# A two-layer graph network on one core: the last row tile of layer 2 as a group of its own, and x loaded after the fourth gather

## The chip, the cores and the metric

One core of one Trainium2 chip runs the whole program. The metric is device time in microseconds (us). The kernel before has a median of 527.46 us over 3 runs (526.98 to 530.27).

## The reference, cut to what matters

There are N = 3125 nodes with D = 128 features and E = 103125 edges, sorted by destination.

```python
# layer 1: mean over incoming and over outgoing edges, a root product, residual, layer norm
mean_in  = segment_sum(x[src], dst, N) / maximum(deg_in, 1)[:, None]
mean_out = segment_sum(x[dst], src, N) / maximum(deg_out, 1)[:, None]
x1 = layernorm(x + 0.5 * (mean_out @ W_out.T + b_out) + 0.5 * (mean_in @ W_in.T + b_in)
               + x @ W_root.T + b_root)
# layer 2: graph attention with self loops, residual, layer norm
h = x1 @ W_gat
e = leaky_relu((h @ att_src)[src] + (h @ att_dst)[dst], 0.2)
w = exp(e - segment_max(e, dst)[dst])
out = layernorm(x1 + segment_sum(h[src] * w / segment_sum(w, dst)[dst], dst, N) + bias)
```

## The kernel before, in words

The edge lists become a dense N x N matrix of edge counts, 25 row tiles of 125 nodes, and both layers are dense products with it. There are five stages.

**Prelude (0 to 37 us).** The sync queue (SP) loads dst, then x, then the weights and bias rows; ScalarE's queue loads src. VectorE makes a key of each edge (`flat`), ScalarE's queue stores them to DRAM (`flat_keys`), and GpSimd fetches them back as five gathers of windows (L530), each of which needs a start index from VectorE (L843 to L847). VectorE turns each window into keys (L872 to L875), TensorE transposes them, ScalarE saves them (`save_keys`, L625). VectorE then counts the valid edges and writes `flag` (L888); every engine reads it and branches into `fast`.

x is also split into three bf16 parts whose sum is x to f32 precision. ScalarE makes the first (L606, all of x in one instruction), VectorE the rest x - first (L865, `X1`), ScalarE the second from it (L633), VectorE the third (L960, a fifth in each step of tile 0).

**Count tiles (38 to 330 us).** Tile t has five steps g; step number n = 5t + g. In each VectorE makes one-hot rows (`onehots`, L902, double buffered), TensorE multiplies them to counts (`build`, L1410, one PSUM bank, so a build waits until the one before it is evicted), and ScalarE evicts (`at_evict`, L644). From tile 1 on TensorE also does `sum_in` of the tile before with the three parts of x (L1420), from tile 4 on `sum_out` (L1433). From tile 1 on VectorE adds up degrees (L913, L915); from tile 2 on ScalarE adds degrees of the turned tile (L651). SP stores each tile to DRAM and transposes it back. In this stage stands also the root product x @ W_root in five parts: `root_transposes` (L1369) and `root_products` (L1377) on TensorE, `root_x` (L615) and `root_h` (L620) on ScalarE. The table `ROOT_AT` says after which build each part stands. No scheduler is at work: each engine executes in the order in which the code is written.

**Tail of layer 1 and projections (330 to 373 us).**

**Layer 2 (373 to 516 us).** Five groups of five row tiles. For each group and each of the 25 column blocks h, VectorE makes a block of weights for five row tiles (L1090, ten buffers `Vs`), and TensorE multiplies each with `H` (L1547, f32, so two passes a product), into five slots of one PSUM bank pair.

**Finish of a group.** `row_group` divides, adds the residual and takes statistics (L1054 to L1066), GpSimd takes the power -1/2 (L546), `normalize_group` applies it (L1072), and SP stores five tiles in two transfers. For groups 0 to 3 this stands within the next group's blocks; for the last group nothing stands behind it.

Of the kernel before, what the change touches and what calls it, by code (L numbers as in the profile page):

```python
# [7 lines left out]
def gnn_resnorm_kernel(nc, x, src, dst, W_in, b_in, W_out, b_out, W_root, b_root,  # L8
# [46 lines left out]
    ROOT_AT = {(0, 1): 0, (0, 3): 1, (1, 1): 2, (1, 3): 3, (2, 1): 4, (2, 3): 5}  # L55
# [23 lines left out]
    with ctx:  # L79
# [48 lines left out]
        ident_b = sb("ident_b", [P, P], bf16)  # L128
# [50 lines left out]
        fin5 = [S[0][:, b * 5 * D:(b + 1) * 5 * D].rearrange("p (i d) -> p i d", i=5) for b in range(2)]  # L179
        a_row = sums_out  # L180
# [53 lines left out]
        YT = [bank[1][:, 0:512], bank[1][:, 512:1024]]  # L234
        HP = [bank[3][0:P, 0:512], bank[3][0:P, 512:1024]]
        WA = bank[1][:, 0:2]
        VT = bank[3][0:1, 1022:1024]

# [14 lines left out]
        s_ld = {k: sem("loaded_" + k) for k in ("dst", "next", "src", "w", "att", "rows", "x")}  # L253
# [66 lines left out]
        s_parts = sem("x_parts_step")  # L320
# [23 lines left out]
        s_v = sem("weight_block_ready")  # L344
        s_vused = sem("weight_block_used")
# [82 lines left out]
        def _(sp):  # L428
# [3 lines left out]
            by_rows(sp, X[:, :, :], xv, s_ld["x"])  # L432
# [5 lines left out]
            for k, r in enumerate((b_in, b_out, b_gat, b_root)):  # L438
                sp.dma_start(bc[:, k, :], r.rearrange("(a d) -> a d", a=1).broadcast_to([P, D])).then_inc(s_ld["rows"], 16)

            sp.wait_ge(s_flag, 1)

            def fast():
# [11 lines left out]

                def store(g):
                    sp.wait_ge(s_gfin, g + 1)
                    by_rows(sp, out[g * 625:(g + 1) * 625, :].rearrange("(i p) d -> p i d", p=P), fin5[g % 2], s_res[g % 2])

                for n in range(5 * NG):  # L460
                    g, c = n // 5, n % 5
                    if n >= RING:
                        sp.wait_ge(s_v, 5 * (n - RING + 1))
                    sp.dma_start(chunk[n % RING].rearrange("p i h d -> p i (h d)"),
                                 counts_t[5 * g:5 * g + 5, :, c * 640:(c + 1) * 640].rearrange("i p x -> p i x")
                                 ).then_inc(s_load[n % RING], 16)
# [4 lines left out]
                sp.wait_ge(s_res[0], 32 * 3)  # L471
# [40 lines left out]
        def _(pool):  # L512
# [24 lines left out]
            def fast():  # L537
                for i in range(4):
                    pool.memset(at[i][:, :, P:128], 0.0).then_inc(s_atpad, 1)
                for c in range(len(QUADS)):  # L540
                    pool.wait_ge(s_ve5, c + 1)
                    ge(pool, s_y5a, c - 1)
                    pool.tensor_tensor(rstd4[c % 2][:, :], ve4[c % 2][:, :], mhalf[:, 0:4], ALU.pow).then_inc(s_rs5, 1)  # L543
                for g in range(NG):
                    pool.wait_ge(s_gve, g + 1)
                    pool.tensor_tensor(rstd[:, :], ve5[:, :], mhalf[:, 0:5], ALU.pow).then_inc(s_grs, 1)  # L546

            def general():
# [5 lines left out]
                pool.wait_ge(s_parts, 3)  # L554
# [41 lines left out]
        def _(act):  # L596
# [8 lines left out]
            act.wait_ge(s_ld["x"], 32)  # L605
            act.activation(X3[:, :, 0, :], X[:, :, :], ACT.Copy).then_inc(s_parts, 1)  # L606
# [21 lines left out]

            for g in range(G):
                save_keys(g)  # L630
                if g == 2:
                    act.wait_ge(s_parts, 2)
                    act.activation(X3[:, :, 1, :], X1[:, :, :], ACT.Copy).then_inc(s_parts, 1)  # L633
            act.wait_ge(s_flag, 1)

            def fast():
# [16 lines left out]
                for t in range(T + LAG):  # L653
                    for g in range(NG):
                        if t < T:
                            at_evict(t, g)
                        if (t, g) in ROOT_AT:
# [142 lines left out]
        def _(dve):  # L800
# [52 lines left out]
            chain.add(V.tensor_copy(ident_b[:, :], ident[0:P, 0:P]))  # L853
# [9 lines left out]
            dve.wait_ge(s_ld["x"], 32)  # L863
            dve.wait_ge(s_parts, 1)
            V.tensor_tensor(X1[:, :, :], X[:, :, :], X3[:, :, 0, :], ALU.subtract).then_inc(s_parts, 1)  # L865
# [28 lines left out]
            def fast():  # L894
# [55 lines left out]

                V.tensor_copy(Wa_wide[:, :], Wa[:, 1:2].broadcast_to([D, P])).then_inc(s_wide, 1)
                onehots(0)
                for t in range(T + LAG):
                    for g in range(NG):
                        onehots(NG * t + g + 1)
                        if t == 0:
                            h = slice(5 * g, 5 * g + 5)
                            if g == 0:
                                dve.wait_ge(s_parts, 3)
                            ins = V.tensor_tensor(X3[:, h, 2, :], X1[:, h, :], X3[:, h, 1, :], ALU.subtract)  # L960
                            if g == NG - 1:
                                ins.then_inc(s_parts, 1)
                        elif t <= T:
# [84 lines left out]
                def row_group(g):  # L1048

                    o = bank[g % 4][0:P, 0:5 * FS5].rearrange("p (i x) -> p i x", i=5)  # L1050
                    f = fin5[g % 2]
                    dve.wait_ge(s_vused, T * (g + 1))
                    ge(dve, s_res[g % 2], 32 * (g // 2))
                    fchain(V.tensor_scalar(rden5[:, :], o[:, :, D], DEN_EPS, None, ALU.add))  # L1054
                    fchain(V.reciprocal(rden5[:, :], rden5[:, :]))  # L1055
                    for i in range(5):
# [3 lines left out]
                    for i in range(5):  # L1060
                        fchain.add(V.bn_stats(st6[:, i, :], f[:, i, :]))  # L1061
                    fchain.wait()
                    for i in range(5):
                        fchain.add(V.bn_aggr(mv[:, i, :], st6[:, i, :]))  # L1064
                    fchain.wait()
                    V.tensor_scalar(ve5[:, :], mv[:, :, 1], EPS, None, ALU.add).then_inc(s_gve, 1)  # L1066

                def normalize_group(g):
                    f = fin5[g % 2]
                    dve.wait_ge(s_grs, g + 1)  # L1070
                    for i in range(5):
# [3 lines left out]
                for n in range(T * NG):  # L1075
# [14 lines left out]
                    V.scalar_tensor_tensor(out=Vs[n % SLOTS], in0=a_row[0:P, g * 625:(g + 1) * 625]  # L1090
                                           .rearrange("p (i d) -> p i d", i=5), scalar=p_big[:, h:h + 1],
                                           in1=c[0:P, :, hh, 0:P], op0=ALU.max, op1=ALU.mult).then_inc(s_v, 1)
# [4 lines left out]
                row_group(NG - 1)  # L1097
                normalize_group(NG - 1)
# [242 lines left out]
        def _(pe):  # L1341
# [52 lines left out]

            for g in range(G):
# [8 lines left out]
            def fast():  # L1404
# [38 lines left out]
                for t in range(T + LAG):  # L1443
                    for g in range(NG):
                        if t < T:
                            build(NG * t + g)
                        if (t, g) in ROOT_AT:
                            j = ROOT_AT[t, g]
                            if j:
# [3 lines left out]
                        if 1 <= t <= T:  # L1453
                            if (t, g) == (1, 0):
                                pe.wait_ge(s_parts, 4)
# [78 lines left out]
                for n in range(T * NG):  # L1534
# [11 lines left out]
                    for i in range(5):  # L1546
                        ins = M.matmul(bank[g % 4][0:P, i * FS5:i * FS5 + D + 1], Vs[n % SLOTS][:, i, :], H[:, h, :],  # L1547
                                       start=False, stop=(h == T - 1 and i in (2, 4)))
                    ins.then_inc(s_vused, 1)

            def general():
                for j in range(T // 5):
# [144 lines left out]
```

## Time and profile before

| | |
|---|---|
| median of 3 runs | 527.46 us |
| profiled execution: its own time, span | 528.43 us, 526.5 us |
| TensorE matmul busy | 470.2 us (89%) |
| VectorE busy | 457.2 us (87%) |
| ScalarE busy | 228.8 us (43%) |
| GpSimd busy | 27.8 us (5%) |
| mean granted TensorE clock | 0.961 of full speed |

The page's PEclk row is below full speed only in the first four of its 40 slices, in one slice after 370 us and in the last. TensorE's busy row is 9 in nearly all slices between 80 and 520 us; in the first 52 us it is 2, 3, 3 and 7. Times in the timeline and the chain are counted from the span's start.

### The profile page before, as it was taken

To read this page: it belongs to the slowest core of one execution; us is meant where nothing else is said; L and a number is where in the kernel's file an instruction comes from. 1 tells how busy PE (TensorE), PEld (TensorE's weight loads), DVE (VectorE), ACT (ScalarE), POOL (GpSimd) and SP (SyncE) were. 2 spreads that over 40 slices of the span, in tenths; PEclk is the share of its full clock that TensorE was granted. 3 is DMA by queue.
4 is the path that set the end of the run, shared out by engine and by line. 5 is a ranking of instruction groups with operands and counts; after the bars stand their busy time and mean duration, and the time that the engine had idled before them with its cause. 6 is when DMAs were issued, how large, how long until landed. Compare 5 with 4: busy or idle time off the path is not lost. (4 is left out here: it accounts for less than half of the span.)

```text
span 526.5 us, 12537 instructions
## 1 busy us (share of the span) xinstructions
PE 470.2 (89%) x5277; PEld 400.4 (76%) x5277; DVE 457.2 (87%) x798; ACT 228.8 (43%) x510; POOL 27.8 (5%) x39
## 2 busy tenths in 40 slices
PE   2337999889989999999999999999799999999992
PEld 1216987677777878777887876586699999999992
DVE  5969899999999989989989995785888989898943
ACT  1244697666666656666666673136930000000000
POOL 2420000000000000000000000121000101010100
PEclk9857999999999999999999999999799999999997
DMA  9311466546546466554565552006254644636101
GB/s 193 83 29 62 128 158 187 159 128 173 141 133 181 127 169 131 142 180 135 154 131 156 152 165 63 1 14 237 65 188 126 182 155 129 209 107 208 49 1 29
DMA packets 109742, 67.91 MB, mean 129 GB/s; under 512 B 82718, under 2 KB 105981, under 8 KB 109681
## 3 DMA queue, kind: packets, MB, share of 16 engines
q1 hardware_dynamic: 108890, 65.58, 44.8%
q8 instruction: 44, 0.72, 0.6%
q10 hardware_dynamic: 310, 0.83, 0.5%
q0 software_dynamic: 480, 0.64, 0.5%
q14 instruction: 18, 0.14, 0.1%
HBM read 24.07 MB, written 22.49 MB: 88 GB/s over the span
## 5 line engine op out<-in xcount | busy, mean ns | idle before, releaser
L902 DVE TENSOR_TENSOR window_space<-iota_b,window_space 128x2560 bf16<-128x2560 bf16 x125 | 185.5, 1484 | 3.3 <-PE bank L1410 3.0
L1547 PEld LDWEIGHTS bank<-H,AT 125*125 125x125 f32 x1250 | 141.1, 190 | 0.7 <-issue 0.2
L1547 PE MATMUL bank<-H,AT 125*125 125x129 f32 x1250 | 141.0, 276 | 0.0
L644 ACT ACTIVATE AT<-bank 128x625 bf16<-128x625 f32 x125 | 88.3, 707 | 95.4 <-PE bank L1410 95.2
L1420 PE MATMUL bank<-AT,parts 125*128 125x125 bf16 x1875 | 123.6, 218 | 0.6 <-ACT sums_in L667 0.6
L1090 DVE SCALAR_TENSOR_TENSOR AT<-sums_out,p_big,AR 125x625 f32<-125x625 f32 x125 | 102.4, 866 | 9.8 <-PE bank L1547 8.3
L1420 PEld LDWEIGHTS bank<-AT,parts 125*128 125x128 bf16 x1875 | 106.5, 97 | 2.2 <-issue 1.2
L1410 PEld LDWEIGHTS bank<-window_space 128*128 128x128 bf16 x1250 | 70.1, 99 | 44.3 <-issue 21.9
L1410 PE MATMUL bank<-window_space 128*128 128x125 bf16 x1250 | 81.8, 212 | 16.9 <-DVE window_space L902 15.4
L1433 PE MATMUL bank<-AR,parts 125*128 125x500 bf16 (+1 forms) x252 | 58.4, 354 | 0.1
L915 DVE TENSOR_TENSOR all_rc<-all_rc,AT 125x625 uint16<-125x625 uint16 x120 | 57.7, 481 | 0.6 <-ACT AT L644 0.6
L1433 PE MATMUL bank<-S,parts 125*128 125x500 bf16 (+1 forms) x189 | 44.8, 354 | 0.0
L651 ACT ACTIVATE AR<-AR 125x625 bf16<-125x625 bf16 x60 | 43.0, 717 | 0.0
L651 ACT ACTIVATE S<-S 125x625 bf16<-125x625 bf16 x45 | 32.2, 716 | 0.0
L1433 PEld LDWEIGHTS bank<-AR,parts 125*128 125x128 bf16 x252 | 21.3, 98 | 13.2 <-DVE sums_out L936 0.3
L936 DVE TENSOR_TENSOR sums_out<-sums_out,bank 128x500 f32<-128x500 f32 (+1 forms) x42 | 25.8, 613 | 5.3 <-PE bank L1433 5.1
L543 POOL TENSOR_TENSOR rstd<-ve,mhalf 125x4 f32<-125x4 f32 x7 | 7.7, 1097 | 314.0 <-DVE ve L1000 314.0
L1433 PEld LDWEIGHTS bank<-S,parts 125*128 125x128 bf16 x189 | 15.9, 98 | 10.1
L948 DVE SCALAR_TENSOR_TENSOR X<-bank,deg_in,H 125x128 f32<-125x128 f32 x25 | 8.6, 349 | 13.6 <-PE bank L1441 13.6
L1433 PE MATMUL bank<-X,parts 125*128 125x500 bf16 (+1 forms) x84 | 20.1, 354 | 0.0
L546 POOL TENSOR_TENSOR rstd<-ve,mhalf 125x5 f32<-125x5 f32 x5 | 8.0, 1605 | 153.2 <-DVE ve L1066 153.2
L1349 PE MATMUL bank<-AT 125*125 125x512 bf16 (+1 forms) x20 | 5.9, 478 | 9.8 <-DVE AT L832 9.8
(156 smaller groups left out, 350.5 us busy)
## 6 DMA issues: line engine op xcount, KB each, us to landing
counts_t<-AT SPq DMA_DIRECT2D x25, 800.0 KB, 3.4
AR<-counts_t SPq DMA_DIRECT2D x25, 800.0 KB, 4.8
X<-in_x_dram SPq DMA_DIRECT2D x1, 1400.0 KB
out_dram<-S SPq DMA_DIRECT2D x5, 280.0 KB
S<-in_src_dram ACTq DMA_DIRECT2D x1, 360.9 KB
S<-in_dst_dram SPq DMA_DIRECT2D x1, 360.9 KB
flat_keys<-S ACTq DMA_DIRECT2D x1, 360.9 KB
AR<-counts_t SPq DMA_TRANSPOSE x12, 5.5
```

Source lines behind the costliest of these rows:

```text
L546: pool.tensor_tensor(rstd[:, :], ve5[:, :], mhalf[:, 0:5], ALU.pow).then_inc(s_grs, 1)
L644: act.activation(at[t % 4][:, :, g * w:(g + 1) * w].rearrange("p h (w l) -> p h w l", l=WN), slots(BP, 128).rearrange("p w (l h) -> p h w ...
L651: act.activation(a, a, ACT.Copy, accum_out=deg_part[:, t * NG + g:t * NG + g + 1]).then_inc(s_ar, 1)
L902: V.tensor_tensor(all_hots[:, n % 2].rearrange("p i w k h -> p (i w) k h"), iota_b[:, :, :].rearrange("p (a k) h -> p a k h", a=1).broadca ...
L915: ins = V.tensor_tensor(deg_sum16[:, h, :], deg_sum16[:, h, :], at[t % 4][0:P, h, 0:P], ALU.add)
L936: ins = V.tensor_tensor(sums_out[:, c0:c0 + w], sums_out[:, c0:c0 + w], o, ALU.add)
L948: V.scalar_tensor_tensor(out=X1[:, t, :], in0=MI[t % 2], scalar=deg_in[:, t:t + 1], in1=H[:, t, 0:D], op0=ALU.mult, op1=ALU.add).then_inc( ...
L1090: V.scalar_tensor_tensor(out=Vs[n % SLOTS], in0=a_row[0:P, g * 625:(g + 1) * 625] .rearrange("p (i d) -> p i d", i=5), scalar=p_big[:, h:h ...
L1410: ins = M.matmul(BP[:, w * 128 + FIRST[h]:w * 128 + P], col_hot[:, n % 2, w, :, h], row_hot[:, n % 2, w, FIRST[h]:P, h], start=(h == 0), s ...
L1420: ins = M.matmul(AI[:, 0:P], X3[:, h, j, :], at[t % 4][0:P, h, 0:P], start=(h == 0 and j == 0), stop=(h == T - 1 and j == 2))
L1433: ins = M.matmul(OP[m % 2][:, 0:w], X3[:, t, j, :], ar[t % TURNED][0:P, 4 * c:4 * c + w // P, 0:P], start=(t == lo and j == 0), stop=(t == ...
L1547: ins = M.matmul(bank[g % 4][0:P, i * FS5:i * FS5 + D + 1], Vs[n % SLOTS][:, i, :], H[:, h, :], start=False, stop=(h == T - 1 and i in (2, ...
```

## The change

The loads of x leave their place at the head of the sync queue. They now stand at the end of the prelude's loads, behind a wait for the fourth gather, as tiles 0 to 11 and tiles 12 to 24. VectorE's two subtractions are gone. For each of seven groups of up to four tiles TensorE puts x - first part into PSUM (an f32 product of x with the identity and a bf16 product of the first part with minus the identity), ScalarE rounds it to the second part, TensorE adds minus the second part, and ScalarE rounds that to the third. These steps stand in tile 0 and the first steps of tile 1 (`PARTS_AT`); the five root parts move later, from steps (0,1) to (2,3) to steps (1,3) to (3,3).

In layer 2 the last group's blocks are four tiles wide, the 25 products of the last tile follow behind them into a PSUM bank of its own, and the finish and the store are done once for four tiles and once for the last.

```diff
-    ROOT_AT = {(0, 1): 0, (0, 3): 1, (1, 1): 2, (1, 3): 3, (2, 1): 4, (2, 3): 5}
+    ROOT_AT = {(1, 3): 0, (2, 0): 1, (2, 2): 2, (2, 4): 3, (3, 1): 4, (3, 3): 5}
+    HI_TILES = 12
+    PARTS_AT = {(n // NG, n % NG): n for n in range(NC + 1)}
...
 # sync queue
-            by_rows(sp, X[:, :, :], xv, s_ld["x"])
...
+            sp.wait_ge(s_win[G - 2], 16)
+            by_rows(sp, X[:, 0:HI_TILES, :], xv[:, 0:HI_TILES, :], s_ld["x"])
+            by_rows(sp, X[:, HI_TILES:T, :], xv[:, HI_TILES:T, :], s_ld["x_last"])
...
-                store(NG - 1)
+                store_last(NG, 0, 4)
+                store_last(NG + 1, 4, 5)
...
 # ScalarE
+            def first_part(lo, hi):
+                act.wait_ge(s_ld["x_last" if lo else "x"], 32)
+                act.activation(X3[:, lo:hi, 0, :], X[:, lo:hi, :], ACT.Copy).then_inc(s_parts, 1)
...
+            def second_part(c):
+                act.wait_ge(s_diff, c + 1)
+                act.activation(X3[:, slice(*QUADS[c]), 1, :], rest_of(c), ACT.Copy).then_inc(s_mid, 1)
...
+            def third_part(c):
+                act.wait_ge(s_rest, c + 1)
+                act.activation(X3[:, slice(*QUADS[c]), 2, :], rest_of(c), ACT.Copy).then_inc(s_lo, 1)
...
 # VectorE
-            V.tensor_tensor(X1[:, :, :], X[:, :, :], X3[:, :, 0, :], ALU.subtract).then_inc(s_parts, 1)
...
-                            ins = V.tensor_tensor(X3[:, h, 2, :], X1[:, h, :], X3[:, h, 1, :], ALU.subtract)
...
+                    if g == NG - 1:
+                        V.scalar_tensor_tensor(out=V_one[:, h, :], in0=a_row[0:P, N - P:N], scalar=p_big[:, h:h + 1],
+                                               in1=c[0:P, 4, hh, 0:P], op0=ALU.max, op1=ALU.mult).then_inc(s_v1, 1)
...
-                row_group(NG - 1)
-                normalize_group(NG - 1)
+                row_group(NG - 1, 0, 4)
+                normalize_group(NG - 1, 0, 4)
+                row_group(NG - 1, 4, 5)
+                normalize_group(NG - 1, 4, 5)
...
 # TensorE
+            def less_first_part(c):
+                lo, hi = QUADS[c]
+                pe.wait_ge(s_parts, 1 if hi <= HI_TILES else 2)
+                ge(pe, s_lo, c - 3)
+                o = REST[c % 4][:, 0:(hi - lo) * D]
+                M.matmul(o, ident[0:P, 0:P], X[:, lo:hi, :], start=True, stop=False)
+                M.matmul(o, minus_ident_b[:, :], X3[:, lo:hi, 0, :], start=False, stop=True).then_inc(s_diff, 1)
...
+            def less_second_part(c):
+                lo, hi = QUADS[c]
+                pe.wait_ge(s_mid, c + 1)
+                M.matmul(REST[c % 4][:, 0:(hi - lo) * D], minus_ident_b[:, :], X3[:, lo:hi, 1, :], start=False, stop=True,
...
+                for h in range(T):
+                    pe.wait_ge(s_v1, h + 1)
+                    M.matmul(ONE[:, 4 * FS5:4 * FS5 + D + 1], V_one[:, h, :], H[:, h, :],
+                             start=(h == 0), stop=(h == T - 1)).then_inc(s_vused, 1)
```

ScalarE in tile 0, before, from the branch on the flag:

```order
L403 COMPARE_AND_BRANCH
L644 ACTIVATE AT<-bank 128x25x25 [waits window_counts_built] x2
L615 ACTIVATE x5T<-bank 128x500 [waits tail_xT_transposed]
L616 ACTIVATE x5T<-bank 128x125
L644 ACTIVATE AT<-bank 128x25x25 [waits window_counts_built] x2
```

The same place now (L674 is the eviction, L655 the second part, L647 the first part, L659 the third):

```order
L413 COMPARE_AND_BRANCH
L674 ACTIVATE AT<-bank 128x25x25 [waits window_counts_built]
L655 ACTIVATE parts<-bank 125x4x128 [waits x_less_first_part_in_PSUM]
L647 ACTIVATE parts<-X 125x13x128 [waits loaded_x_last]
L655 ACTIVATE parts<-bank 125x4x128 [waits x_less_first_part_in_PSUM]
L674 ACTIVATE AT<-bank 128x25x25 [waits window_counts_built]
L659 ACTIVATE parts<-bank 125x4x128 [waits x_less_two_parts_in_PSUM]
L655 ACTIVATE parts<-bank 125x4x128 [waits x_less_first_part_in_PSUM]
L674 ACTIVATE AT<-bank 128x25x25 [waits window_counts_built]
```

The eviction of the second build now stands behind three other instructions, one of which waits for the last load of x; from then on two roundings stand between two evictions.

TensorE between the first two builds of tile 0 now (L1463 is a build, L1439 the f32 product with the identity, L1440 and L1445 the bf16 products with minus the identity):

```order
L1463 MATMUL bank<-window_space 128x75
L1439 MATMUL bank<-X,ident 125x512 [waits x_first_parts_made]
L1440 MATMUL bank<-parts,minus_ident_b 125x512
L1439 MATMUL bank<-X,ident 125x512 [waits x_first_parts_made]
L1440 MATMUL bank<-parts,minus_ident_b 125x512
L1463 MATMUL bank<-window_space 128x125 [waits onehots_ready,AT_group_ready]
```

Before, the two builds followed each other with nothing between.

VectorE at the end of layer 2 now (L1128 is the last tile's block; L1087 to L1099 `row_group`, L1105 `normalize_group`):

```order
L1128 SCALAR_TENSOR_TENSOR S<-sums_out,p_big,AR 125x125
L1087 TENSOR_SCALAR rden<-bank 125x4 [waits result_stored0,weight_block_used]
L1088 RECIPROCAL rden<-rden 125x4 [waits row_group_finish_step]
...
L1105 TENSOR_SCALAR S<-S,mv,rstd 125x128 [waits row_group_rstd]
L1105 TENSOR_SCALAR S<-S,mv,rstd 125x128 x3
L1087 TENSOR_SCALAR rden<-bank 125x1 [waits weight_block_used]
L1088 RECIPROCAL rden<-rden 125x1 [waits row_group_finish_step]
...
L1105 TENSOR_SCALAR S<-S,mv,rstd 125x128 [waits row_group_rstd]
```

The finish of five tiles has become one of four tiles and one of a single tile; the second can start only when the first has left VectorE.

## Rows read from the trace of the kernel before

**Rows 1.** Timeline of the prelude: start us, us, engine, line, operation, idle before
```profile
12.98 0.77 ACTq L418 DMA_DIRECT2D flat_keys<-S  x2
18.89 1.41 POOL L530 DMA_INDIRECT AT<-flat_keys,AR  x1 [15.47 <-DMA flat_keys<-S]
...
21.36 3.48 DVE L865 TENSOR_TENSOR X<-X,parts 125x3200 f32<-125x3200 f32 x1
22.23 3.69 POOL L530 DMA_INDIRECT AT<-flat_keys,AR  x1 [0.30 <-issue]
...
27.75 1.21 POOL L530 DMA_INDIRECT AT<-flat_keys,AR  x1 [0.30 <-issue]
...
31.64 0.35 DVE L872 TENSOR_SCALAR AT<-AT,AR 125x256 f32<-125x256 f32 x1
...
36.83 0.15 DVE L888 TENSOR_TENSOR flag<-total 1x1 int32<-1x1 f32 x1
```

**Rows 2.** DMA busy tenths, 0 to 40 us in slices of 1 us; issues of the page
```profile
DMA  0469999999999995321003420013322000000000
...
counts_t<-AT SPq DMA_DIRECT2D x25, 800.0 KB, 3.4
```

**Rows 3.** Timeline: the first one-hot rows, then builds number 5, 10 and 20
```profile
38.16 2.88 DVE L902 TENSOR_TENSOR window_space<-iota_b,window_space 128x2560 bf16<-128x2560 bf16 x2
...
49.74 0.64 PE L1410 MATMUL bank<-window_space 128*128 128x125 bf16 x10 [1.45 <-DVE window_space L902]
...
62.37 0.66 PE L1410 MATMUL bank<-window_space 128*128 128x125 bf16 x10
...
80.37 0.64 PE L1410 MATMUL bank<-window_space 128*128 128x125 bf16 x10 [0.33 <-DVE window_space L902]
```

**Rows 4.** Windows of TensorE alone: us, busy (instructions), granted clock, DMA share, GB/s
```profile
44.00:45.00 1.00, 0.48 (x6) 0.50 0.00 0
45.00:46.00 1.00, 0.54 (x11) 0.99 0.00 0
...
53.00:54.00 1.00, 1.00 (x6) 0.50 0.00 0
```

**Rows 5.** Timeline: an eviction, a rounding from PSUM; root product, root transposes, sum_in of tile 2
```profile
40.76 0.72 ACT L644 ACTIVATE AT<-bank 128x625 bf16<-128x625 f32 x1 [5.67 <-PE bank L1410]
...
43.68 0.59 ACT L615 ACTIVATE x5T<-bank 128x500 f32<-128x500 f32 x1 [0.39 <-PE bank L1369]
...
64.32 1.33 PE L1377 MATMUL bank<-WrT,x5T 128*125 128x128 f32 x10
...
65.49 0.70 PE L1369 MATMUL bank<-ident,X 125*128 125x125 f32 x5
...
66.02 0.99 PE L1420 MATMUL bank<-AT,parts 125*128 125x125 bf16 x15
```

**Rows 6.** Windows, tiles 2 and 3: busy of PE, PEld, DVE, ACT, POOL, clock, DMA
```profile
61.59:71.54 9.95, 9.89 (x154) 9.39 (x152) 9.18 (x10) 8.43 (x18) 0.00 (x0) 1.00 0.60 167
71.54:81.00 9.46, 8.71 (x151) 7.78 (x149) 9.46 (x11) 8.65 (x22) 0.00 (x0) 1.00 0.64 186
```

**Rows 7.** Page, costliest groups: a bf16 product of 500 columns
```profile
L1433 PE MATMUL bank<-AR,parts 125*128 125x500 bf16 (+1 forms) x252 | 58.4, 354 | 0.1
```

**Rows 8.** Chain that ended last: the 125 products (two passes each) of group 3
```profile
460.93 27.55 PE bank L1547 x250
```

**Rows 9.** Timeline: finish of the last group
```profile
516.45 0.17 DVE L1054 TENSOR_SCALAR rden<-bank 125x5 f32<-125x5 f32 x1 [9.69 <-PE bank L1547]
...
516.88 1.39 DVE L1057 SCALAR_TENSOR_TENSOR S<-bank,rden,X 125x128 f32<-125x128 f32 x5
...
520.12 1.17 POOL L546 TENSOR_TENSOR rstd<-ve,mhalf 125x5 f32<-125x5 f32 x1 [26.24 <-DVE ve L1066]
521.33 1.37 DVE L1072 TENSOR_SCALAR S<-S,mv,rstd 125x128 f32<-125x128 f32 x5 [1.28 <-POOL rstd L546]
```

**Rows 10.** GB/s in 40 slices of 520 to 527 us
```profile
GB/s 0 0 0 0 0 0 47 0 0 0 0 0 0 47 0 0 0 0 0 0 91 225 225 219 234 217 252 220 179 15 0 0 0 0 0 0 0 0 0 47
```

More of the change, by code:

```diff
@@ L250, in slots @@
             return b[0:rows, 0:n * 128].rearrange("p (k j) -> p k j", j=128)[:, :, 0:w]
-        s_ld = {k: sem("loaded_" + k) for k in ("dst", "next", "src", "w", "att", "rows", "x")}
+        s_ld = {k: sem("loaded_" + k) for k in ("dst", "next", "src", "w", "att", "rows", "x", "x_last")}
         s_xt = [sem("xt_loaded0"), sem("xt_loaded1")]
@@ L454, in fast, with store_last @@
                 sp.wait_ge(s_out, NC * len(SUM_GROUPS))
+                def store_last(n, lo, hi):
+                    sp.wait_ge(s_gfin, n)
+                    by_rows(sp, out[(T - 5 + lo) * P:(T - 5 + hi) * P, :].rearrange("(i p) d -> p i d", p=P),
+                            fin5[0][:, lo:hi, :], s_res[0])
                 def store(g):
@@ L543, in fast @@
                     pool.tensor_tensor(rstd4[c % 2][:, :], ve4[c % 2][:, :], mhalf[:, 0:4], ALU.pow).then_inc(s_rs5, 1)
-                for g in range(NG):
-                    pool.wait_ge(s_gve, g + 1)
-                    pool.tensor_tensor(rstd[:, :], ve5[:, :], mhalf[:, 0:5], ALU.pow).then_inc(s_grs, 1)
+                for n, (lo, hi) in enumerate([(0, 5)] * (NG - 1) + [(0, 4), (4, 5)]):
+                    pool.wait_ge(s_gve, n + 1)
+                    pool.tensor_tensor(rstd[:, lo:hi], ve5[:, lo:hi], mhalf[:, lo:hi], ALU.pow).then_inc(s_grs, 1)
             def general():
@@ L1046, in fast, with row_group @@
                 fchain = Chain(dve, s_fs)
-                def row_group(g):
+                def row_group(g, lo=0, hi=5):
                     o = bank[g % 4][0:P, 0:5 * FS5].rearrange("p (i x) -> p i x", i=5)
+                    if lo:
+                        o = ONE[:, 0:5 * FS5].rearrange("p (i x) -> p i x", i=5)
                     f = fin5[g % 2]
[L1052 to L1056, printed above, removed]
+                    tiles = range(lo, hi)
+                    dve.wait_ge(s_vused, T * (g + 1 + lo // 4))
+                    if not lo:
+                        ge(dve, s_res[g % 2], 32 * (g // 2))
+                    fchain(V.tensor_scalar(rden5[:, lo:hi], o[:, lo:hi, D], DEN_EPS, None, ALU.add))
+                    fchain(V.reciprocal(rden5[:, lo:hi], rden5[:, lo:hi]))
+                    for i in tiles:
                         fchain.add(V.scalar_tensor_tensor(out=f[:, i, :], in0=o[:, i, 0:D], scalar=rden5[:, i:i + 1],
@@ L1545, in fast @@
                                      .rearrange("p (a j) -> p a j", a=1).broadcast_to([P, 2, 2 * P]), start=True, stop=False)
-                    for i in range(5):
+                    k = 5 if g < NG - 1 else 4
+                    for i in range(k):
                         ins = M.matmul(bank[g % 4][0:P, i * FS5:i * FS5 + D + 1], Vs[n % SLOTS][:, i, :], H[:, h, :],
-                                       start=False, stop=(h == T - 1 and i in (2, 4)))
+                                       start=False, stop=(h == T - 1 and i in (2, k - 1)))
                     ins.then_inc(s_vused, 1)
+                for h in range(T):
+                    pe.wait_ge(s_v1, h + 1)
+                    M.matmul(ONE[:, 4 * FS5:4 * FS5 + D + 1], V_one[:, h, :], H[:, h, :],
+                             start=(h == 0), stop=(h == T - 1)).then_inc(s_vused, 1)
             def general():
+                pe.wait_ge(s_ld["x"], 32)
+                pe.wait_ge(s_ld["x_last"], 32)
                 for j in range(T // 5):
```

82 lines of the change are left out of this document (51 added, 31 removed).

## The prediction, made before the run

> **What bounds the kernel now.** I read the start and the end first, since the change touches nothing between tile 4 and the last group of layer 2. The timeline of the prelude shows a chain: the flat keys' store is issued at 12.98 us, the first gather starts only at 18.89, when the store has landed, and five gathers follow on GpSimd. The third takes 3.69 us, the first 1.41 and the fifth 1.21; VectorE's subtraction of x lies over it from 21.36 to 24.84. The fifth starts at 27.75, its window is in use at 31.64, and the flag stands at 36.83 [rows 1]. The DMA engines are busy without a break from 3 to 15 us [rows 2], which is x (1.6 MB) among the other loads. In tile 0, five steps take 11.6 us (38.16 to 49.74), though TensorE waits for VectorE; tile 1 takes 12.6, tiles 2 and 3 together 18.0 [rows 3]. Part of tile 1 is TensorE's clock: the granted clock rose to 2.4 GHz at 45 us, after six us of interrupted builds, and was back at 1.2 GHz at 53, after the sparse end of tile 0 [rows 4]. In tile 2 TensorE is busy 9.89 of 9.95 us; in tile 3 VectorE is busy all of 9.46, while TensorE has slack [rows 6]. At the end, the last group's products run 27.55 us (as group 3's do) [rows 8], VectorE has idled 9.69 us for them, and then the finish of five tiles stands alone: 516.45 to 522.70, and a store up to 526.5 [rows 9].
>
> **Prelude.** With x out of the way the store of the flat keys has the DMA engines almost to itself. Bounds: it lands as before, at 18.89 (gain 0), or as the 800 KB store of counts does, 3.4 us after issue [rows 2], at 16.4 (gain 2.5). I take 17.0, near the second, since x is what fills the queues up to 15 us: gain 1.9. The dst load is ahead of x on its own queue; I give it nothing.
>
> The third gather's excess is 3.69 - 1.21 = 2.5 us; VectorE's subtraction ends 1.08 us ahead of its end, about one undisturbed gather [rows 1]. I read that as a gather held until VectorE is done, and count 2.4 gained. The Trainium skill (SBUF — State Buffer, on the engine port read and write table) says that a VectorE instruction with two SBUF inputs contends with a GpSimd instruction that reads SBUF, and by that the trace agrees, with 2.5 us; the same section says that a tensor_tensor was not seen to stall a software DMA, and by that nothing of the 2.5 would come back. That second reading is a rival below. The start indices are all known before the new gathers need them, so the fifth window comes 1.9 + 2.4 = 4.3 us earlier, and with it the flag: VectorE, TensorE and ScalarE have the same or less to do between.
>
> x is now issued when the fourth gather lands, about 26 us (the fifth window at 31.64 - 4.3, less 1.5 for one gather). Before, its load was issued at about 2 us and the DMA engines were busy until 16, with every other load in between [rows 2]; so both halves are there by 26 + 14 = 40 us at the very latest, and alone rather by 35. The first half is needed by ScalarE ahead of the flag (32.5 us), the second 5.5 us into tile 0 (39 us). Cost nothing; if it came later, ScalarE's evictions would stand behind it one to one.
>
> **Tile 0.** One group of four x tiles costs TensorE an f32 product of 512 columns: 110 ns a pass of 129 columns (27.55 us over 250) [rows 8], so 2 x 0.44 = 0.87 us, and two bf16 products at less than 0.35 each [rows 7], some 0.22. At the low clock twice that. After build 0 (done 2.6 us after the first one-hot, the start of the eviction in rows 5) two groups stand ahead of build 1, which I put at the low clock: 2 x 2.2, so build 1 starts at 7.0 instead of 3.4. ScalarE has meanwhile one rounding (0.59), the first part of 13 tiles (1664 columns, 1.9 us by the same rate) and another rounding [rows 5], then evicts at 7.7. After that a step is one eviction and two roundings on ScalarE, 0.72 + 2 x 0.59 = 1.9, beside 0.5 + 0.22 + 1.1 = 1.8 on TensorE; with the hand-over 2.1 [rows 5], not far from the 2.1 to 2.3 of a step before, which VectorE set [rows 3]. Build 5 then starts at 14.5 rather than 11.6: 2.9 lost. What VectorE no longer does in tile 0 is worth nothing, since it waits for builds.
>
> **Tile 1.** TensorE has five builds and sum_ins at 1.42 each (tile 2: 9.95 less a root pair of 1.70 and a root product of 1.17, over five [rows 5, 6]), 0.75 left of the parts and one set of root transposes, 0.5: 8.4. VectorE's pace of 1.8 a step [rows 6] gives 9.0, which I take. Before it was 12.6, with two and a half root pairs and the low clock at 53 us. Build 10 at 23.5 instead of 24.2: the loss falls to -0.7.
>
> **Tiles 2 and 3.** The root steps come here: four pairs of 1.70 and a product of 1.17, with 10 x 1.42: 22.2 against 18.0. VectorE is one set of one-hots ahead when tile 4 begins, which gives back 0.5. Sum of tiles 0 to 3: -0.7 + 4.2 - 0.5 = **3.0 us lost**. Bounds: 1.0, if TensorE is at full clock from the first group; 6, if each of some 12 steps costs 0.25 more in hand-overs between ScalarE and TensorE. I stay nearer the lower end, since these are rows of the same loop. From tile 4 on, a lateness or a lead passes on unchanged.
>
> **End.** The last tile's 50 passes take 50 x 0.110 = 5.5 us behind the four-tile products; TensorE's total is the same. VectorE makes 25 blocks more, of at most 0.26 us each (the step of five instructions of 128 columns in 1.39 us [rows 9]), 6.6 us against its idle 9.69 us: hidden. Finish of four tiles: 6.25 less one of each per-tile step, 5.6 us, so VectorE is free when TensorE has been done for 0.1 us. Finish of one tile: VectorE's chain was 3.67 us up to the power (516.45 to 520.12); without four scalings (1.05) and four pairs of statistics (an estimate, 1.2) 1.4 remain; power 1.17; one normalisation 0.34; gaps 0.1: 3.0 us. So results are ready 3.1 us after TensorE instead of 6.3: 3.2 gained. The store of five tiles moves for 1.6 us at some 225 GB/s [rows 10]; one tile's for 0.3: 1.3, of which I take 1.1, because the issues don't shrink as much. The Trainium skill (DMA: Bandwidth & Descriptors, on the fixed and variable cost) has a variable part of bytes / 436 GB/s, by which 256 KB fewer would give 0.6; the measured rate is half that. **End: 4.3 gained** (3.5 to 5).
>
> **Sum.** 4.3 - 3.0 + 4.3 = 5.6 us. The profiled execution took 528.43, so 522.8; the median of the runs is 0.97 below it, so **521.8 us**. A difference of 1% is 5.3 us, about what a measurement of this kernel can tell from no change; the forecast sits on it.
>
> **Rivals.**
> 1. *Tile 0 to 3 eat the whole gain of the prelude* (loss 6, the upper bound). For: ScalarE and TensorE are released by each other in every step. Against: ScalarE has a step's slack in tile 1. 528.43 - 4.3 + 6 - 4.3 - 1.0 = 524.8. Chance 0.18.
> 2. *The third gather stays long* (the second reading of the port rule), since its cause is not VectorE. Against: its end follows VectorE's by one gather. 2.4 less: 524.2. Chance 0.12.
> 3. *More comes back*: the store lands at 16.4, the first group is at full clock, tile 0 costs little. Loss 1, prelude 4.9: 518.9 to 519.3. For: in tile 0 TensorE is now busy nearly throughout, and the clock's fall at 53 us had a sparse tile ahead of it. Chance 0.22.
> 4. *Slower*: TensorE stays at 1.2 GHz through tiles 0 and 1. A step of tile 0 then takes 1.0 + 0.44 + 2.2 = 3.6 instead of 2.1 (four steps: +6), tile 1 some 16.5 instead of 9 (+7.5): 3.0 + 13.5 lost, 521.8 + 13.5 = 535. It decides from about 11 us more at the low clock on, as each costs half. For: it was at the low level at 44 and at 53 us. Against: it rose at 45 in a stretch half idle. Chance 0.06.
> 5. Forecast as worked out, 520.5 to 523: chance 0.42.
>
> The range reaches over cases 1, 2, 3 and 5 with their bounds: 517.5 to 525.5. Faster by over 1% (below 522.2): 0.22 of case 3 and some 0.26 of case 5, with a little of the others: 0.5. Slower by over 1%: 0.06. Within: 0.44.
>
> **What would show it.** Prelude: the first gather's start at 17 us, all five gathers near 1.3 us, the flag at 32.5. Wrong, if the third is still over 3. Tile 0: build 5 at 14.5 us after the first one-hot, build 10 at 23.5, build 20 at 45; ScalarE's idle time in tile 0 small. If ScalarE waits for x_last, the load was mis-sized. End: VectorE's first finish done within 0.3 us of TensorE's last product, the last power 1.4 us later, and under 7 us from TensorE's end to the span's (10.1 before). The forecast fails if the prelude's gain is under 3 or tiles 0 to 3 lose over 5.

## The result

The changed kernel takes 519.32 us (median of 4 runs, 518.66 to 522.09) against 527.28 before: ratio 0.9849, 95% interval 0.9817 to 0.9881. That is 8.0 us less, where 5.6 were forecast. Its profiled execution took 519.52 us with a span of 517.6, 8.9 less than the span before. So the account below is of 8.9 us, of which 1.25 will turn out to be luck.

The prelude in the timeline (start us, us, engine, line, operation), to be held against [rows 1]:

```profile
13.20 0.77 ACTq L428 DMA_DIRECT2D flat_keys<-S  x2
16.32 1.42 POOL L549 DMA_INDIRECT AT<-flat_keys,AR  x1 [12.89 <-DMA flat_keys<-S]
...
19.56 1.21 POOL L549 DMA_INDIRECT AT<-flat_keys,AR  x1 [0.30 <-issue]
...
22.59 1.33 POOL L549 DMA_INDIRECT AT<-flat_keys,AR  x1 [0.30 <-issue]
25.49 3.77 SPq L428 DMA_DIRECT2D X<-in_x_dram  x4
26.81 0.35 DVE L908 TENSOR_SCALAR AT<-AT,AR 125x256 f32<-125x256 f32 x1 [0.17 <-DMA AT<-flat_keys,AR]
31.25 1.48 ACT L647 ACTIVATE parts<-X 125x1536 bf16<-125x1536 f32 x1 [1.86 <-DMA X<-in_x_dram]
32.00 0.15 DVE L924 TENSOR_TENSOR flag<-total 1x1 int32<-1x1 f32 x1
33.19 1.49 DVE L938 TENSOR_TENSOR window_space<-iota_b,window_space 128x2560 bf16<-128x2560 bf16 x1 [0.93 <-issue]
```

From the store's issue to the first gather it is 3.1 us instead of 5.9, the third gather takes 1.21 instead of 3.69, and the fifth window is in use at 26.81 instead of 31.64. The first one-hot starts 4.97 us earlier. The first half of x is there at 31.25, in time for the flag.

Tiles 0 to 3, in windows cut at builds 5, 10, 15 and 20 (us; busy of PE, PEld, DVE, ACT, POOL; granted clock; DMA share; GB/s). First the kernel before, cut alike, then the changed one:

```profile
38.16:49.74 11.58, 6.80 (x71) 6.17 (x71) 11.58 (x12) 5.52 (x10) 0.30 (x3) 0.70 0.00 0
49.74:62.37 12.63, 12.13 (x156) 11.53 (x156) 10.42 (x12) 6.28 (x11) 0.00 (x0) 0.86 0.46 132
62.37:72.32 9.95, 9.89 (x151) 9.39 (x151) 9.18 (x11) 8.49 (x19) 0.00 (x0) 1.00 0.60 167
72.32:80.37 8.05, 7.30 (x126) 6.63 (x126) 8.05 (x10) 7.41 (x17) 0.00 (x0) 1.00 0.72 204
```

```profile
33.19:47.13 13.94, 12.39 (x72) 7.03 (x73) 10.02 (x8) 9.39 (x15) 0.43 (x4) 0.76 0.03 6
47.13:55.27 8.14, 8.14 (x137) 7.77 (x136) 8.14 (x11) 6.05 (x13) 0.00 (x0) 1.00 0.71 203
55.27:67.38 12.11, 11.99 (x171) 11.63 (x171) 10.79 (x12) 10.26 (x23) 0.00 (x0) 1.00 0.70 163
67.38:77.89 10.51, 9.89 (x153) 9.41 (x151) 8.25 (x9) 9.17 (x23) 0.00 (x0) 1.00 0.57 128
```

Tile 0 is 2.4 us longer and now TensorE's, tile 1 is 4.5 shorter at an unbroken full clock, tiles 2 and 3 are 4.6 longer with the root steps. The granted clock rose from 1.2 to 2.4 GHz shortly before 40 us, with TensorE at work since build 0 (34.74):

```profile
39.00:40.00 1.00, 1.00 (x3) 0.54 0.00 0
40.00:41.00 1.00, 1.00 (x13) 1.00 0.00 0
```

The four sum to 44.70 against 42.21. VectorE had 8.25 of tile 3's 10.51 us to do, where it was busy throughout before, so it enters tile 4 ahead and gives 0.94 back by build 30 (98.70 against 102.12, 3.42 us earlier). From build 30 to the last build the lead stays 3.42 to 3.44.

TensorE's products of layer 2 in the chain that ended last (start us, us), to be held against [rows 8]:

```profile
370.72 29.20 PE bank L1611 x250
399.92 0.42 PE bank L1607 x2
400.34 27.53 PE bank L1611 x250
...
484.20 22.05 PE bank L1611 x200
```

The chain of the kernel before has, for the same group:

```profile
374.61 29.99 PE bank L1547 x250
```

The first group of layer 2 took 29.20 us here and 29.99 before, where every later one of five tiles takes 27.53 to 27.55. Each group opens with two products of zeros that clear its bank; with those of the first group (0.61 us here, 1.07 before) the lead grew from 3.44 to 4.68 us.

The end in the timeline, to be held against [rows 9]:

```profile
506.07 5.70 PE L1616 MATMUL bank<-H,S 125*125 125x129 f32 x50
506.27 0.16 DVE L1087 TENSOR_SCALAR rden<-bank 125x4 f32<-125x4 f32 x1 [2.13 <-PE bank L1611]
...
509.41 1.01 POOL L565 TENSOR_TENSOR rstd<-ve,mhalf 125x4 f32<-125x4 f32 x1 [20.33 <-DVE ve L1099]
510.45 1.12 DVE L1105 TENSOR_SCALAR S<-S,mv,rstd 125x128 f32<-125x128 f32 x4 [1.12 <-POOL rstd L565]
511.80 0.16 DVE L1087 TENSOR_SCALAR rden<-bank 125x1 f32<-125x1 f32 x1 [0.23 <-PE bank L1616]
...
513.36 0.55 POOL L565 TENSOR_TENSOR rstd<-ve,mhalf 125x1 f32<-125x1 f32 x1 [2.94 <-DVE ve L1099]
513.94 0.35 DVE L1105 TENSOR_SCALAR S<-S,mv,rstd 125x128 f32<-125x128 f32 x1 [0.66 <-POOL rstd L565]
```

VectorE is done with four tiles 0.2 us before TensorE's last product (511.77). The last tile is ready 2.5 us behind that instead of 6.3, and the span ends 5.8 behind it instead of 10.05.

The account of the 8.9 us: prelude 5.0; tiles 0 to 5 minus 1.55; first group of layer 2 1.25; end 4.2.

### The profile page after: what moved, and what is told of

It is laid out like the page before. It is cut to its first block and busy times, and to the rows that moved or that the text cites. A ratio compares the mean times of both kernels' runs of the same rounds, so it can differ in the third digit from the quotient of the medians.

```text
span 517.6 us, 12637 instructions
## 1 busy us (share of the span) xinstructions
PE 475.4 (92%) x5305; PEld 402.5 (78%) x5305; DVE 454.3 (88%) x820; ACT 232.7 (45%) x524; POOL 25.6 (5%) x40
## 5 line engine op out<-in xcount | busy, mean ns | idle before, releaser
L1611 PEld LDWEIGHTS bank<-H,AT 125*125 125x125 f32 x1200 | 134.6, 189 | 0.5
L1611 PE MATMUL bank<-H,AT 125*125 125x129 f32 x1200 | 134.6, 275 | 0.0
L674 ACT ACTIVATE AT<-bank 128x625 bf16<-128x625 f32 x125 | 88.3, 707 | 86.3 <-PE bank L1463 86.2
L1124 DVE SCALAR_TENSOR_TENSOR AT<-sums_out,p_big,AR 125x625 f32<-125x625 f32 (+1 forms) x125 | 99.8, 839 | 7.9 <-PE bank L1611 6.1
L1463 PEld LDWEIGHTS bank<-window_space 128*128 128x128 bf16 x1250 | 69.8, 98 | 39.8 <-issue 20.4
L1463 PE MATMUL bank<-window_space 128*128 128x125 bf16 x1250 | 80.8, 210 | 11.9 <-DVE window_space L938 11.4
L565 POOL TENSOR_TENSOR rstd<-ve,mhalf 125x5 f32<-125x5 f32 (+2 forms) x6 | 8.3, 1382 | 148.9 <-DVE ve L1099 148.9
```

Of the source, the lines that this page charges most:

```text
L565: pool.tensor_tensor(rstd[:, lo:hi], ve5[:, lo:hi], mhalf[:, lo:hi], ALU.pow).then_inc(s_grs, 1)
L674: act.activation(at[t % 4][:, :, g * w:(g + 1) * w].rearrange("p h (w l) -> p h w l", l=WN), slots(BP, 128).rearrange("p w (l h) -> p h w ...
L1124: V.scalar_tensor_tensor(out=Vs[n % SLOTS][:, 0:k, :], in0=a_row[0:P, g * 625:g * 625 + k * P] .rearrange("p (i d) -> p i d", i=k), scalar ...
L1463: ins = M.matmul(BP[:, w * 128 + FIRST[h]:w * 128 + P], col_hot[:, n % 2, w, :, h], row_hot[:, n % 2, w, FIRST[h]:P, h], start=(h == 0), s ...
```

## The experiments

### The two halves alone

The kernel before with the end alone. Only the hunks of the change for layer 2 are in it:

```diff
+                    if g == NG - 1:
+                        V.scalar_tensor_tensor(out=V_one[:, h, :], ...)
...
+                row_group(NG - 1, 4, 5)
+                normalize_group(NG - 1, 4, 5)
...
+                store_last(NG + 1, 4, 5)
```

> The kernel before with the end alone of the change: last tile's products, finish and store by themselves, x loaded and split as before. Theory A (the end's gain stands by itself, 10.05 us from TensorE's last product to the span's end before, 5.8 after): about 4.2 us less than before, 523.1 us, TensorE's last product where it was (516.4). Rival B (the extra weight blocks slow layer 2 and only the lead of the other part hid it): last product 1 us or more later, gain under 3.5 us.

Measured: 523.38 us against 527.27, ratio 0.9936 (0.9906 to 0.9966). From TensorE's last product (514.42) to the end of the span (520.4) it is 6.0 us. VectorE waited 2.11 us for the four-tile products, so it did not hold TensorE up:

```profile
508.92 0.16 DVE L1068 TENSOR_SCALAR rden<-bank 125x4 f32<-125x4 f32 x1 [2.11 <-PE bank L1568]
```

This is theory A as to the end itself. TensorE's last product was expected where it was and came 2.0 us earlier, in stretches that the edit doesn't touch: the prelude ended 1.4 us later (below), tiles 0 to 5 took 0.5 less, and the first group of layer 2 with its zero products took 2.9 less (27.53 us without them). So the whole difference of the two traces, 6.1 us, is no measure of the end; the 4.05 us behind the last product are, and the medians' 3.9 agree.

The changed kernel with the end of the kernel before:

```diff
-                row_group(NG - 1, 4, 5)
-                normalize_group(NG - 1, 4, 5)
...
-                store_last(NG, 0, 4)
-                store_last(NG + 1, 4, 5)
+                store(NG - 1)
```

> The changed kernel with the end as before. Theory A (prelude gains 5.0 us, tiles 0 to 5 give 1.55 back): first one-hot at 33.2, builds from number 30 on 3.4 us earlier than before, about 3.4 us less than before if layer 2 begins with TensorE's clock as low as before, 4.7 less if it begins as in the changed kernel's trace (522.6 to 523.9). Rival B (most of the total comes from the end): less than 2 us gained, over 525.

Measured: 523.62 us, ratio 0.9902 (0.9873 to 0.9930), within A's 522.6 to 523.9. First one-hot at 32.94. Build 30 came 4.2 us earlier than before, not the 3.4 expected. Its first group of layer 2 took 30.07 us. By medians the halves give 3.9 and 3.65, together 7.5, the whole 8.0: within their intervals they add.

### The prelude: the load of x and the subtraction

The changed kernel with x loaded at the head of the queue again:

```diff
-            sp.wait_ge(s_win[G - 2], 16)
-            by_rows(sp, X[:, 0:HI_TILES, :], ...)
-            by_rows(sp, X[:, HI_TILES:T, :], ...)
...
             sp.dma_start(next_i[0:P - 1, :], ...)
+            by_rows(sp, X[:, 0:HI_TILES, :], ...)
+            by_rows(sp, X[:, HI_TILES:T, :], ...)
```

> The changed kernel with both loads of x back at the head of the sync queue; the parts are still made by TensorE and ScalarE, so VectorE has no subtraction beside the gathers. Theory A (two separate gains in the prelude: the store of the flat keys lands 2.6 us earlier without x in the queues, and the third gather is 2.5 us shorter without the subtraction): first gather at 18.9 instead of 16.3, all gathers 1.2 to 1.4 us, first one-hot at about 35.7, total 2.5 us more than the changed kernel, 521.8. Rival B (the long third gather was the load of x or its landing, not VectorE): third gather again over 3 us, total 5 us more, 524.3. Rival C (the store's late landing has nothing to do with x): first gather at 16.3, total as the changed kernel.

Measured: 523.14 us, ratio 0.9899 (0.9851 to 0.9946), some 3.8 more than the changed kernel. Its gathers in the timeline:

```profile
19.39 1.42 POOL L548 DMA_INDIRECT AT<-flat_keys,AR  x1 [15.97 <-DMA flat_keys<-S]
21.12 1.21 POOL L548 DMA_INDIRECT AT<-flat_keys,AR  x1 [0.30 <-issue]
22.63 1.21 POOL L548 DMA_INDIRECT AT<-flat_keys,AR  x1 [0.30 <-issue]
```

The store lands 3.1 us later (it was issued at 12.83), and no gather is long: A, with a store term larger than the 2.6 expected. B and C fall. The first one-hot comes 3.04 us later than in the changed kernel. The two traces differ by 3.7 us in all: tiles 0 to 5 took 0.6 less here, and the first group of layer 2 with its zero products 1.3 more (30.02 us without them), which no edit touched.

The kernel before with VectorE's subtraction behind the keys:

```diff
-            V.tensor_tensor(X1[:, :, :], X[:, :, :], X3[:, :, 0, :], ALU.subtract).then_inc(s_parts, 1)
             for g in range(G):
                 ... keys of window g
+            V.tensor_tensor(X1[:, :, :], X[:, :, :], X3[:, :, 0, :], ALU.subtract).then_inc(s_parts, 1)
```

> The kernel before with VectorE's subtraction of x moved from beside the gathers to behind the last window's keys (ScalarE's second part moves behind it). Nothing else. Theory A (VectorE's subtraction holds the third gather): the third gather takes 1.2 to 1.4 us instead of 3.69, the fifth starts at 25.3 instead of 27.75; the subtraction's 3.5 us now stand ahead of the flag, so the flag comes about 1 us later than before. Rival B (x's load holds it): the third gather still over 3 us, the flag 3.5 us later.

Measured in a single run: 526.99 us; the gathers take 1.41, 1.21, 1.21, 1.21 and 1.26 us, the fifth starts at 25.52, the flag stands at 38.10. A. The third gather:

```profile
22.48 1.21 POOL L530 DMA_INDIRECT AT<-flat_keys,AR  x1 [0.31 <-issue]
```

The same, with a VectorE reduction of one input in the subtraction's old place (an extra computation whose result nobody reads):

```diff
+            dve.wait_ge(s_ld["x"], 32)
+            V.tensor_reduce(out=red[:, :], in_=X[:, :, :], axis=AX, op=ALU.add)
```

> The kernel with the late subtraction, and in the subtraction's old place beside the gathers a VectorE reduction of x to 25 columns: one input from SBUF instead of two, about as long (3.4 us); its result is used nowhere. Theory A (it is the second SBUF input that holds a gather, not VectorE being busy): all gathers 1.2 to 1.4 us, as without it. Rival B (any long VectorE instruction holds a gather that starts under it): the gather that starts under the reduction takes over 3 us.

Measured in a single run: 530.26 us. VectorE and GpSimd beside each other:

```profile
21.07 3.48 DVE L864 TENSOR_REDUCE red<-X 125x25 f32<-125x3200 f32 x1
```

```profile
21.68 1.21 POOL L531 DMA_INDIRECT AT<-flat_keys,AR  x1 [0.30 <-issue]
23.20 1.21 POOL L531 DMA_INDIRECT AT<-flat_keys,AR  x1 [0.30 <-issue]
```

Two gathers start under 3.48 us of a busy VectorE and neither is held. Theory A: a busy VectorE alone does not hold a gather. The reduction differs from the subtraction in two things, though: it reads one tile and not two, and it writes 25 columns and not 3200. Against the writing speaks an instruction of the kernel before that reads PSUM, writes 825 columns to SBUF and runs until 19.43, over the start of the first gather:

```profile
18.36 1.07 DVE L843 TENSOR_SCALAR_CACHE_REDUCE sums_out<-bank,AR 125x825 f32<-125x825 f32 x1
```

That gather (18.89) took 1.41 us, as every first gather does (1.41 to 1.42 in all traces). So the second input from SBUF is what is left, by this row and not by a run of its own. The hold begins only for a gather that starts after that instruction: in the trace before, the second gather (20.60) was under way when the subtraction began at 21.36 and took 1.33; in the end-alone kernel the subtraction began at 20.94, ahead of the second gather:

```profile
20.94 3.48 DVE L875 TENSOR_TENSOR X<-X,parts 125x3200 f32<-125x3200 f32 x1
```

```profile
21.43 4.08 POOL L540 DMA_INDIRECT AT<-flat_keys,AR  x1 [0.30 <-issue]
25.82 1.21 POOL L540 DMA_INDIRECT AT<-flat_keys,AR  x1 [0.30 <-issue]
```

It ends 1.1 us after the subtraction, as the third did before. In the kernel with the late root steps (next section) the subtraction began 0.1 us ahead of the second gather:

```profile
20.84 3.48 DVE L865 TENSOR_TENSOR X<-X,parts 125x3200 f32<-125x3200 f32 x1
```

```profile
20.94 4.47 POOL L530 DMA_INDIRECT AT<-flat_keys,AR  x1 [0.30 <-issue]
```

One gather is held in each, but not the same one. This, with a store that landed 6.9 us after its issue instead of 5.9, is why this kernel's prelude is 1.4 us longer than before for the same code.

### The root steps

The kernel before with the root steps at their later places:

```diff
-    ROOT_AT = {(0, 1): 0, (0, 3): 1, (1, 1): 2, (1, 3): 3, (2, 1): 4, (2, 3): 5}
+    ROOT_AT = {(1, 3): 0, (2, 0): 1, (2, 2): 2, (2, 4): 3, (3, 1): 4, (3, 3): 5}
```

> The kernel before with the root products at the places of the changed kernel, steps (1,3) to (3,3), and nothing else. Theory A (their place costs, because tile 0 had TensorE time to spare and tiles 2 and 3 have none): build 30 comes 1.5 to 3 us later after the first one-hot than before (63.96 us), total 1.5 to 3 us more. Rival B (what tiles 0 to 3 lose in the changed kernel comes from the parts of x in tile 0): under 0.5 us more.

Measured: 527.81 us against 527.33, ratio 1.0013 (0.9988 to 1.0038). Build 30 starts 64.29 us after the first one-hot, against 63.96, 63.45, 62.78 and 63.80 in four traces with the roots in their old places: 0.3 to 1.5 us. So A's size fails on the average, and B's bound of 0.5 isn't shown either: the medians differ by 0.5 us, with an interval from -0.6 to 2.0. Tile 1 gets shorter by what leaves it (9.3 us instead of 12.63), tiles 2 and 3 longer (22.6), and VectorE's lead gives 0.9 back. In the changed kernel build 30 stands at 65.51, 65.46, 65.0, 64.9 and 65.05 in five traces: another 0.6 to 1.2 for the parts of x.

### The clock: ahead of the first build, and ahead of layer 2

The changed kernel with the first x - first part ahead of build 0:

```diff
+                less_first_part(0)
                 for t in range(T + LAG):
...
-                            if n == 0:
-                                less_first_part(0)
-                            else:
+                            if n:
```

> The changed kernel with TensorE's first x - first part ahead of the first build, in the 3.1 us in which it waits for the first one-hots, instead of behind it. Theory A (build 1 stands 5.2 us behind build 0 for two groups of parts at the low clock): build 1 at about 4.5 us after the first one-hot instead of 6.8, everything from then on 1 to 2 us earlier, total 1 to 2 us less than the changed kernel. Rival B (tile 0 is set by ScalarE's roundings and the first part of 13 tiles): build 5 at 13.5 to 14 as now, no gain.

Measured: 518.51 us (516.65 to 519.22), ratio 0.9806 (0.9767 to 0.9844). Build 1 at 4.43 us after the first one-hot, build 5 at 12.56, build 30 at 64.13: theory A in kind. Against the five traces of the changed kernel up to build 30 it gains 0.8 to 1.4 us, of the 1 to 2 expected; the medians differ by 0.8, which is less than their intervals can tell apart. In its trace the first group of layer 2 took 29.91 us, so its span is only 0.2 us shorter than the changed kernel's.

The changed kernel with 14 products of zeros in TensorE's idle time ahead of layer 2:

```diff
                 pe.wait_ge(s_gms, 1)
+                for _ in range(14):
+                    M.matmul(bank[0][0:P, 0:500], zeros_b[:, 0:P], zeros_b[:, :]
+                             .rearrange("p (a j) -> p a j", a=1).broadcast_to([P, 2, 2 * P]), start=True, stop=True)
```

> The changed kernel with 14 bf16 products of zeros (500 columns, into a bank that is cleared right after) on TensorE in its idle time ahead of layer 2. Theory A (the clock falls or not in that idle time, which made the first group of layer 2 take 29.99 us in the trace before, 29.20 in the changed kernel's, 27.53 where it didn't fall): first group 27.5 us, total 1.5 to 2.5 us less than the changed kernel (about 517.3), and less spread between runs. Rival B (the first group is longer for another cause, its weight blocks or H tiles coming late): still over 29 us; total the same or up to 0.5 us more.

Measured: 517.56 us (517.40 to 517.85), ratio 0.9801 (0.9767 to 0.9836). First group 27.53 us; theory A. The idle time ahead of layer 2 in the changed kernel's timeline; then TensorE alone in windows (us, busy, granted clock, DMA share, GB/s), the changed kernel and this one:

```profile
370.11 0.61 PE L1607 MATMUL bank<-zero_w 125*125 125x500 bf16 x2 [2.56 <-ACT H L754]
```

```profile
370.00:371.00 1.00, 0.89 (x7) 1.00 0.00 0
371.00:372.00 1.00, 1.00 (x7) 0.51 0.06 16
...
373.00:374.00 1.00, 1.00 (x7) 0.50 0.00 0
374.00:375.00 1.00, 1.00 (x9) 0.78 0.73 99
375.00:376.00 1.00, 1.00 (x12) 1.00 0.97 335
```

```profile
370.00:371.00 1.00, 1.00 (x10) 1.00 0.05 16
371.00:372.00 1.00, 1.00 (x12) 1.00 0.00 0
```

In the changed kernel TensorE idles 2.6 us ahead of 370.1. The granted clock fell from 2.4 to 1.2 GHz at 371.0, when the group had already begun its work, and rose again at 374.4. In the kernel before it fell at 372.7, ahead of the group's first product (373.55), and rose at 379.5:

```profile
372.00:373.00 1.00, 0.00 (x0) 0.85 0.00 0
...
379.00:380.00 1.00, 1.00 (x9) 0.74 1.06 393
```

The Trainium skill (TensorE: Matmul & The Clock Gate, What's actually happening) says that the point at which the clock changes varies by where the first matmul lands; the traces agree that it varies, here from 0.8 us ahead of the first product to 0.9 behind it, and in the end-alone kernel it did not fall at all. The first group took 29.99, 29.20, 27.53, 30.07, 30.02, 29.20, 29.91, 28.46, 29.91 and 29.20 us in ten traces of kernels that enter layer 2 alike, and 27.53 in all three that have the zeros.

Both edits together, and then with 8 more zero products in TensorE's idle time at the end of the prelude, were run in the same rounds as the changed kernel once more. First the changed kernel:

> The changed kernel once more, on the same chip and in the same rounds as the two below. If the clock's fall ahead of layer 2 comes and goes from run to run, its times spread over 2 us or more; about 519.3 us.

Measured: 519.03 us (518.09 to 521.66), ratio 0.9845 (0.9807 to 0.9883); its six runs spread over 3.6 us, as expected.

Both edits:

> The changed kernel with both edits tried: the first x - first part ahead of the first build, and the 14 products of zeros ahead of layer 2. Theory A (the gains add: 0.9 us up to build 30, 1.6 us in the first group of layer 2): 2.5 us less than the changed kernel, 516.8, first group 27.5 us. Rival B (the early part only moved the stretch at the low clock, which costs elsewhere): as with the zeros alone, 517.5.

Measured: 516.40 us (five runs from 516.17 to 516.53, one of 520.23), ratio 0.9802 (0.9762 to 0.9842): 2.6 less than the changed kernel. Build 30 at 64.13, first group 27.53; theory A. Why one of the six runs is 3.8 us longer is open: its trace wasn't kept.

The same with 8 more zero products:

```diff
                 key_transposes(g)
             pe.wait_ge(s_wks, 2 * G)
+            for _ in range(4):
+                M.matmul(bank[1][0:P, 512:1012], zeros_b[:, 0:P], ..., start=True, stop=True)
...
             M.matmul(VT[:, 1:2], Wa[:, 0:1], Wa[:, 0:1], start=True, stop=True).then_inc(s_vtot, 1)
+            for _ in range(4):
+                M.matmul(bank[1][0:P, 512:1012], zeros_b[:, 0:P], ..., start=True, stop=True)
```

> The same with 8 more products of zeros on TensorE in its idle time before and behind the flag's product, at the end of the prelude. Theory A (tile 0 starts at the low clock and pays 5 us of it): the granted clock is at 2.4 GHz by build 0 or 1, build 1 under 4.4 us and build 5 under 12.3 us after the first one-hot, total 1 to 2 us less than without. Rival B (ScalarE, whose evictions, roundings and 13-tile first part take as long, sets tile 0 then): build 5 at 12.4 to 12.6 as without, no gain, and up to 0.5 us lost where the zeros delay the flag.

Measured: 515.42 us (514.68 to 518.86), ratio 0.9781 (0.9741 to 0.9820), the fastest of all. The f32 product ahead of build 0 and the first builds:

```profile
33.47 1.12 PE L1439 MATMUL bank<-X,ident 125*125 125x512 f32 x2 [0.58 <-ACT parts L647]
34.43 0.38 PE L1440 MATMUL bank<-parts,minus_ident_b 125*125 125x512 bf16 x1
34.64 0.64 PE L1469 MATMUL bank<-window_space 128*128 128x125 bf16 x10
...
36.27 0.64 PE L1469 MATMUL bank<-window_space 128*128 128x125 bf16 x10
```

The granted clock was at 2.4 GHz from 33 us on, ahead of build 0. Build 1 stands 3.34 us after the first one-hot and build 5 at 11.58, where the kernel before had it: theory A, 1.0 us. Here too one run of six is over 3 us longer than the others.

## Why the prediction was right in its total, and where its steps missed

The sign and the range (517.5 to 525.5) held; the forecast of 521.8 was 2.5 us too high, so the measured value is below what case 5 allowed the working (520.5 to 523), and is where the third rival put it (518.9 to 519.3). Of that rival's conditions one held, the store's landing (16.3); the first group of parts was not at full clock, and the loss was 1.55 and not 1. The number fits it in part by luck.

**Prelude** (4.3 forecast, 5.0 found). The reading of the third gather held: moving the subtraction alone took it to 1.21. The store's landing was mis-sized: 3.1 us after issue, not 4.0, better than the bound of 3.4 taken from a store of twice the size; with x in front it is 5.9 to 7.0. Both terms were shown apart.

**Tile 0** (2.9 lost forecast, 2.4 found). Two groups of parts took 4.4 us at the low clock, as worked out (35.57 to 39.96). The prediction gives a step 2.1 us with hand-overs, but its build 5 at 14.5 is build 1 at 7.0 and four steps of 1.9; with 2.1 it would have been 15.4 and 3.8 lost. A step took 1.79 us, so no hand-over shows. **Tile 1** took 8.14, not 9.0, the largest miss: TensorE and VectorE were both busy throughout, and VectorE, which had waited for builds in tile 0, came in ahead, so its pace was no bound. **Tiles 2 and 3** took 22.6, forecast 22.2. VectorE's lead at tile 4 was taken at 0.5 and worth 0.94. In all 1.55 lost instead of 3.0: 0.55 of the miss in tile 0, 0.85 in tile 1, 0.45 in the lead, less 0.4 in tiles 2 and 3.

**End** (4.3 forecast, 4.2 found) is right only in its sum. The finish gained 3.7, not 3.2, since the power of one column takes GpSimd 0.55 us, not the 1.17 of five. The store gained 0.5, not 1.1: 3.8 us from the last normalisation to the span's end before, 3.3 now, though a fifth of the bytes move. The Trainium skill's rule for it (DMA: Bandwidth & Descriptors) gave 0.6, and the trace agrees with it, with 0.5, not with my term. The blocks were hidden with less to spare than the prediction says. It set 6.6 us of blocks against 9.69 us of idle time, but the four-tile products end 5.5 us earlier, so 4.2 were free. VectorE still waited 2.13, so the blocks cost 2.1 us net, since the other blocks of the group had shrunk from five tiles to four.

**First group of layer 2** was in no step: 1.25 us of the profiled difference are the clock's fall, a matter of the run. This leaves 8.9 - 1.25 = 7.65 for the change, near the 8.0 of the medians.

On the second reading of the port rule: the Trainium skill (SBUF — State Buffer, Who interferes with whom) has a two-input VectorE instruction contend with a GpSimd instruction that reads SBUF; the late subtraction and the one-input reduction agree with it, with 1.21 us instead of 3.69. That a tensor_tensor leaves a software DMA alone is not what these gathers show, with 3.69, 4.08 and 4.47 us in three traces; the measurement decides. That the gather is held at reading its indices, rather than at another access, was argued from the 1.1 us that it takes after the release and not tested.

The fourth rival (low clock throughout) was far off: in the changed kernel's trace the clock rose shortly before 40 us and did not fall again before 371.

## What to carry to other kernels

Ask of every load what stands in the queues behind it when the first short, critical transfer is issued: 1.6 MB that nobody needs yet cost 3 us ahead of a 0.4 MB store, apart from the engine work that came with it. A tail that stands alone shrank here by splitting off its last piece, because the finish of the rest fits beside that piece's products, 5.3 us beside 5.5; what a poorer fit gives was not tried. And where TensorE idles 2.6 us ahead of a long f32 stretch, a few products of zeros buy back some 1.8 us by the medians, and most of the spread: four runs lay within 0.45 us instead of 3.4, though one of six was still 3.8 us longer when both edits were in.

## What was new about the hardware

A gather by GpSimd that starts under a long VectorE subtraction with both inputs in SBUF waits for its end, up to 3.3 us here, while one that was already under way (20.60 against 21.36) took 1.33 us instead of 1.21, and two that started under a reduction of one input took 1.21. That it is the second input and not the writing rests on one row, as said above. In the changed kernel TensorE's clock fell after the work had begun again: products ran 0.9 us at 2.4 GHz, then 3.4 us at 1.2. So an idle gap is paid for behind it, and by an amount (0 to 2.5 us in the first group) that differs between traces of kernels that are alike there.
